# Second attention on the 64x64 blocks of each sequence, in halves of the partitions

## What was changed

The scores are formed for one sequence at a time, 64 keys by 64 queries. The even sequence of a tile goes to partitions 0 to 63, the odd one to 64 to 127, so a tile takes 64 columns of PSUM where it took 128. Mask and masked scores shrink to 64 columns. The product with the values is done per sequence on its half of the partitions. The mask in the constants shrinks too (642 to 578 columns). The order lists of all four engines are written anew, with the same pieces in them.

```diff
--- before
+++ after
@@ C_TAB @@
- ... "decay": (514, 128)}
-C_COLS = 642
+ ... "decay": (514, 64)}
+C_COLS = 578
@@ PE_ORDER, DVE_ORDER, ACT_ORDER, POOL_ORDER @@
...
@@ -135,7 +134,7 @@
         v1q, v2q = sb("v1q", [P, F], BF16), sb("v2q", [P, FC, D], BF16)
         rows = sb("rows", [P, R_COLS])
         tg = sb("tg", [P, 4])
-        ggamma, gbeta, gb2, maskg = sb("ggamma", [P, D]), sb("gbeta", [P, D]), sb("gb2", [P, D]), sb("maskg", [P, P])
+        ggamma, gbeta, gb2, maskg = sb("ggamma", [P, D]), sb("gbeta", [P, D]), sb("gb2", [P, D]), sb("maskg", [P, L])
         ones, ident16 = sb("ones", [P, P]), sb("ident16", [P, P], FP16)
         scrap = sb("scrap", [P, 1])
         mhalf, phalf = sb("mhalf", [P, 4]), sb("phalf", [P, 4])
@@ -167,7 +166,7 @@
         xn1, xnT, xnTb = ring("xn1_", 2, [P, T, D]), ring("xnT", 2, [P, GT]), ring("xnTb", 2, [P, GT])
         hT = ring("hT", 2, [P, FC, GT])
         u, x2 = ring("u", 2, [P, T, D]), ring("x2_", 4, [P, T, D])
-        x2T, qq, q1, s1 = ring("x2T", 2, [P, GT]), ring("qq", 2, [P, 2, GT]), ring("q1_", 2, [P, GT]), ring("s1_", 2, [P, T, P])
+        x2T, qq, q1, s1 = ring("x2T", 2, [P, GT]), ring("qq", 2, [P, 2, GT]), ring("q1_", 2, [P, GT]), ring("s1_", 2, [P, T, L])
         x3, x3b = ring("x3_", 3, [P, T, D]), ring("x3b", 3, [P, T, D])
         xc, t4 = ring("xc", 2, [P, T, D]), ring("t4_", 2, [P, T, D], FP16)
         small = {n: ring(n, 2, [P, T]) for n in ("amax0", "qf0", "deq0", "amax1", "ms", "deq1")}
@@ -441,15 +440,20 @@
             def c_s(g):
                 pe.wait_ge(q1_ready, g + 1)
                 pe.wait_ge(k1_ready, g + 1)
-                for t in range(T):
-                    m = mm(bC[:, 0, tile(t)], k1[g][:, tile(t)], q1[g % 2][:, tile(t)])
+
+                for t in range(T):
+                    for par in range(2):
+                        c = slice(t * P + L * par, t * P + L * par + L)
+                        m = mm(bC[L * par:L * par + L, 0, t * L:(t + 1) * L], k1[g][:, c], q1[g % 2][:, c])
                 m.then_inc(s1_done, 1)
 
             def c_o(g):
                 pe.wait_ge(s1_ready, g + 1)
                 pe.wait_ge(v1_ready, g + 1)
                 for t in range(T):
-                    m = mm(bC[:, 0, tile(t)], s1[g % 2][:, t, :], v1[g][:, t, :])
+                    for par in range(2):
+                        rows_ = slice(L * par, L * par + L)
+                        m = mm(bC[rows_, 0, tile(t)], s1[g % 2][rows_, t, :], v1[g][rows_, t, :])
                 m.then_inc(o1_done, 1)
 
             def d_t4(g):
@@ -652,8 +656,8 @@
             def c_mask(g):
                 dve.wait_ge(s1_done, g + 1)
                 dve.wait_ge(maskg_ready, 1)
-                V.tensor_tensor(s1[g % 2][:, :, :], bC[:, 0, 0:GT].rearrange("p (t l) -> p t l", t=T),
-                                maskg[:, :].unsqueeze(1).broadcast_to([P, T, P]), ALU.mult).then_inc(s1_ready, 1)
+                V.tensor_tensor(s1[g % 2][:, :, :], bC[:, 0, 0:T * L].rearrange("p (t l) -> p t l", t=T),
+                                maskg[:, :].unsqueeze(1).broadcast_to([P, T, L]), ALU.mult).then_inc(s1_ready, 1)
 
             def c_x3(g):
                 dve.wait_ge(o1_done, g + 1)
@@ -1027,9 +1031,8 @@
     put = {"id": np.eye(P), "center": np.eye(P) - 1.0 / P,
            "qc": np.repeat(np.cos(angle) * scale, 2, 0), "qs": sign * np.repeat(np.sin(angle) * scale, 2, 0),
            "kc": np.repeat(np.cos(angle) / scale, 2, 0), "ks": sign * np.repeat(np.sin(angle) / scale, 2, 0)}
-    diff = np.arange(P)[None, :] - np.arange(P)[:, None]
-    same = (np.arange(P)[None, :] // L) == (np.arange(P)[:, None] // L)
-    put["decay"] = np.where(same & (diff >= 0), 0.96875 ** np.maximum(diff, 0), 0.0)
+    diff = np.arange(L)[None, :] - np.arange(P)[:, None] % L
+    put["decay"] = np.where(diff >= 0, 0.96875 ** np.maximum(diff, 0), 0.0)
     odd = ((np.arange(P) // HD) % 2)[:, None]
     put["even"], put["odd"] = 1 - odd, odd
     for name, a in put.items():
```

More of the change, by code:

```diff
@@ L32 @@
 C_TAB = {"center": (0, 128), "id": (128, 128), "even": (256, 1), "odd": (257, 1), "qc": (258, 64), "qs": (322, 64),
-         "kc": (386, 64), "ks": (450, 64), "decay": (514, 128)}
-C_COLS = 642
+         "kc": (386, 64), "ks": (450, 64), "decay": (514, 64)}
+C_COLS = 578
 C_CENTER, C_FIRST = 128, 258
```

## The computation

```python
x = x + jnp.tanh(g_xattn[1]) * _L1_xattn_ref(_layernorm(x), ctx_1024, ctx_1024, Wq, Wk, Wv)

def _L1_xattn_ref(q, k, v, Wq, Wk, Wv):
    qh = _xpos(q @ Wq)
    kh = _xpos(k @ Wk, inverse_scale=True)
    vh = v @ Wv
    mask = where(i - j >= 0, 0.96875 ** (i - j), 0)      # 64 x 64
    scores = jnp.einsum('bld,bmd->blm', qh, kh) * mask[None, :, :]   # b: 32 sequences
    return scores @ vh
```

## Baseline

| | |
|---|---|
| time, median of 3 | 148.81 us (148.53 to 149.47) |
| profiled execution, time | 149.34 us |
| profiled execution, span | 147.5 us |
| mean granted TensorE clock | 0.996 |
| busy: TensorE, VectorE, ScalarE, GpSimd | 92%, 81%, 72%, 60% |
| chain that ended last: TensorE, GpSimd, issue, VectorE | 60%, 17%, 13%, 4% |

### Profiler output for the unedited kernel

The page is one execution under the profiler, slowest core; times in us unless marked ns, Lnnn a source line. Parts: engine busy times, 40 slices in busy tenths (PEclk is TensorE's granted clock), DMA queues, the critical chain, the costliest instruction groups (busy, mean ns, idle before and its releaser), DMA issues.

```text
span 147.5 us, 4003 instructions
## 1 busy us (share of the span) xinstructions
PE 135.4 (92%) x1284; PEld 114.4 (78%) x1284; DVE 120.0 (81%) x414; ACT 106.1 (72%) x254; POOL 88.0 (60%) x160
## 2 busy tenths in 40 slices
PE   4899999999999999999999999999998988676873
PEld 4579877888879979868987798799896877465652
DVE  0209384399999679999988999999899999999972
ACT  0447777699248855988989999999995862826961
POOL 3100098266649465818557887496788586876450
PEclk9999999999999999999999999999999999999998
DMA  4999800000000000000001000000000010001102
GB/s 117 240 383 415 343 0 0 7 0 2 4 0 2 0 4 0 4 2 0 0 7 36 0 0 27 15 4 0 2 34 7 2 36 0 2 4 36 36 2 71
DMA packets 4628, 6.81 MB, mean 46 GB/s; under 512 B 768, under 2 KB 3200, under 8 KB 4608
## 3 DMA queue, kind: packets, MB, share of 16 engines
q1 hardware_dynamic: 3456, 5.57, 10.5%
q10 hardware_dynamic: 1152, 0.99, 2.3%
HBM read 5.51 MB, written 1.05 MB: 44 GB/s over the span
## 4 chain that ended last, share of the span: by engine, by line
PE 60%; POOL 17%; issue 13%; DVE 4%; ACTq 2%; ACT 1%; POOLq 1%; DVEq 0%
PE bankB L276 16%; PE bankS L276 14%; PE bankK L276 10%; PE bankC L276 7%; PE bankD L276 6%; PE bankS L376 4%; POOL t_rstd L948 3%; POOL t_t L1007 3%; POOL t_t L1001 2%; POOL t_tr L970 2%; POOL t_x3b L1013 2%; POOL t_tr L965 1%; POOL t_q L990 1%; PE bankB L283 1%; PE bankC L283 1%
## 5 line engine op out<-in xcount | busy, mean ns | idle before, releaser
L948 POOL TENSOR_TENSOR t_rstd<-t_mv,t_mhalf 128x2 f32<-128x2 f32 x32 | 22.3, 703 | 15.1 <-DVE t_mv L517 14.5
L510 DVE BATCH_NORM_STATS2 t_stats<-t_x 128x6 f32<-128x128 f32 x64 | 14.7, 276 | 6.9 <-DMA t_x<-in_x 6.1
L979 POOL TENSOR_TENSOR t_x<-t_att,t_x 128x256 f32<-128x256 f32 x8 | 5.8, 730 | 20.0 <-DVE t_att L602 20.0
L276 PE MATMUL bankB<-t_w,t_hT 128*128 128x128 f32 x128 | 17.1, 277 | 0.0
L276 PEld LDWEIGHTS bankB<-t_w,t_hT 128*128 128x128 f32 x128 | 15.8, 192 | 0.7 <-issue 0.3
L862 ACT ACTIVATE t_hT<-bankB,t_b 128x256 f32<-128x256 f32 x32 | 13.1, 473 | 4.1 <-PE bankB L276 4.0
L276 PE MATMUL bankB<-t_xnT,t_w 128*128 128x256 f32 x64 | 15.7, 388 | 0.0
L276 PEld LDWEIGHTS bankS<-t_vbd,t_probT 128*64 128x64 f32 x256 | 11.9, 137 | 2.3 <-issue 1.2
L583 DVE TENSOR_REDUCE t_mx<-bankS 128x8 f32<-128x512 f32 x16 | 10.2, 680 | 4.0 <-PE bankS L276 4.0
L276 PE MATMUL bankS<-t_vbd,t_probT 128*64 128x34 f32 x256 | 13.3, 227 | 0.0
L276 PEld LDWEIGHTS bankB<-t_xnT,t_w 128*128 128x128 f32 x64 | 11.7, 190 | 2.0 <-issue 0.5
(11 more groups left out here) (130 smaller groups left out, 366.9 us busy)
## 6 DMA issues: line engine op xcount, KB each, us to landing
out<-t_res SPq DMA_DIRECT2D x8, 128.0 KB, 1.7
t_ctx<-in_ctxT SPq DMA_DIRECT2D x1, 640.0 KB, 8.1
t_xT<-in_xT SPq DMA_DIRECT2D x1, 640.0 KB, 9.0
t_x<-in_x SPq DMA_DIRECT2D x1, 640.0 KB, 10.0
t_w<-in_w SPq DMA_DIRECT2D x2, 256.0 KB, 7.0
t_rows<-in_rows ACTq DMA_DIRECT2D x1, 448.0 KB, 7.2
t_watt<-in_watt SPq DMA_DIRECT2D x2, 128.0 KB, 4.9
t_ctx<-in_ctxT SPq DMA_DIRECT2D x1, 256.0 KB, 5.3
```

What stands on the lines that cost most here:

```text
L276: return nc.tensor.matmul(out_, lhsT, rhs, start=start, stop=stop)
L510: m = V.bn_stats(stats[:, n, g % 2, t, 0:6], src[:, t, :])
L948: Q.tensor_tensor(rstd[n][g][:, :].unsqueeze(2), mv[n][g][:, :, 1:2], mhalf[:, 0:T].unsqueeze(2), ALU.pow).then_inc(root_ready[n], 1)
```

## On the chip

The kernel now needs 1.7% more time.

The changed kernel took 151.02 us (median of 4 runs, 150.76 to 152.56) against 148.67 us: 1.0173 times as long, 95% interval 1.0091 to 1.0255. It is slower. Ratios are formed from undisturbed runs alone, so a ratio need not be the quotient of two medians.

What follows compares the result with a forecast made beforehand. Up to about 93 us the chain of waits was taken to run almost wholly on TensorE, with VectorE close behind. 148.8 us less 0.2 (TensorE) and 0.6 (VectorE) gave 148.0 us, range 145.8 to 150.4.

Steps and rivals of the forecast that it cites:

- the new order of the four lists: Reordering of all four engines' instruction streams: sign not given by the profile, allowed 1.5 us either way, nothing in the sum.
- the small blocks: Smaller scores, mask and value product: 0.2 us off for TensorE and 0.6 us off for VectorE in the sum.
- VectorE's saving: Mask on VectorE, 256 to 128 elements: 0.14 us less for each of eight groups, 1.1 us in all.
- About half of that should show: Of the 1.1 us saved by the smaller mask on VectorE, about half was to reach the end time.
- the value product: TensorE's product with the values as 8 half-row multiplications: expected 0.45 us, against 0.50 before and 0.88 one after the other.
- 32-row products of the first attention: Model for the value product on TensorE: 16 took 0.64 us, 0.040 each, taken to show that blocks on different rows overlap.
- the scores: TensorE's scores as 8 multiplications of 64 columns instead of 4 of 128: expected to stay at about 0.44 us.
- The products that served as their model: Model for the scores: 16 narrow multiplications of the first attention with 64-column weights, 0.84 us, 0.053 each.
- The way to the slow side: Value-product halves don't overlap, adding eight times 0.38 us to full TensorE, and the new order holds VectorE up: 151 us.

## Afterwards

### Why the prediction was wrong

The changed kernel takes 151.02 us where the kernel before took 148.67 (1.0173 times as long; 1.0198 in a second measurement). The prediction was 148.0 us, with 150.4 us as its upper bound. Two terms of its sum failed, by about as much each: the new order of the four lists, which was left out of the sum, and the small blocks, which were to save 0.8 us.

**The step that failed first: the new order was put at 1.5 us either way, and so at nothing in the sum.** It is the main cause of the slowdown. With the old large blocks and the new lists alone the kernel took 1.0104 times as long as before (1.0060 to 1.0148), about 1.5 us more, at the edge of what was allowed. In the profiles the loss lies in front of the last group's feed-forward normalisation on VectorE. It starts at 122.84 us before and at 124.73 us in the changed kernel, and from there to the last computing piece it is 21.9 us in both. Up to it VectorE has the same pieces in both orders; with only the lists new it was idle 3.6 us more and its instructions took 1.7 us less. Counted from the second group's maximum, which takes off the different starts of the executions, the new lists cost 1.4 us with the large blocks (102.31 and 103.69 us) and 1.5 us with the small ones (102.85 and 104.35 us). Which pieces are at fault stays open, since each of the four mixtures of the two orders showed waits or losses at its own seam; the slowest took 1.0498.

**The second: the small blocks were to give 0.8 us and cost about 0.4.** With the small blocks and the old lists the kernel took 1.003 times as long as before (1.0001 to 1.0060). So they come out slightly bad instead of good. Blocks and order together, 1.5 and 0.4 us, leave 0.6 to 0.9 us of the measured 2.6 to 2.9 (1.0173 and 1.0198 on 148.67) without a term; the interval of the first measurement takes that in. Its place may be the start: in the changed kernel's two profiles VectorE waits 1.0 and 0.7 us for a load of the input right ahead of the second group's maximum, which no trace with the old start shows. No run tried this alone.

**Part of the second: VectorE's saving was counted by half.** The mask fell from 409 to 286 ns, 0.12 us a group where 0.14 was expected. "About half of that should show" failed: none did. With small blocks and old lists VectorE was busy 1.64 us less up to the last normalisation, and yet it took 0.5 us longer from the second group's maximum to there. The saving turned into idle time. The likely reason, read from the traces and not tried by itself, is that TensorE, busy for 29.7 of 30 us in the steady stretch, feeds VectorE and got nothing shorter.

**Part of the second, mis-sized: the value product.** It was expected at 0.45 us for eight products of 64 rows and takes 0.58 us (0.50 before). One after the other they would take 0.88 us by the price of a full-width product, an estimate from four in 0.44 us, so the halves do overlap, but not wholly. The model, 32-row products of the first attention (16 in 0.64 us), was too kind. The Trainium skill, TensorEngine Tiling (Array Packing), Overview, gives the two-fold speedup for a dimension of 64 only as "up to"; the trace, with 0.88 us made 0.58, agrees with that.

**Part of the second, overlooked: what comes behind a small block.** Full-width transposes took 0.44 us behind the large value product and 0.59 us behind the halves, in the same order. The Trainium skill, TensorEngine Tiling (Array Packing), Key Properties, says that changing the tiling mode drains TensorE; the 0.15 us agrees, though no run here separates a drain from another cost. With the value product alone in halves the kernel took 1.0043 times as long as before (1.0015 to 1.0070), about 0.6 us. So the longer product and what it does to its neighbour are enough to turn the blocks from good to slightly bad.

**Right in size: the scores** as eight narrow products were put at about 0.44 us; they take 0.38 to 0.45 us, though part of the gain is given back behind them. The products that served as their model have the same 64-column weights but move 34 columns and not 64, so the match is in part luck. The way to the slow side named 151 us, which came, but by another sum: it had 3 us for value products that don't overlap and no price for the order.

### What to carry to other kernels

A written-out order of a software-pipelined kernel is a change of its own: swap it alone, with the old code under the new lists and the new code under the old ones, before giving its time to anything else. Find the piece from which the rest of the time is constant (here 21.9 us from the last group's normalisation) and one near the start, and count busy and idle time of the engine between them, since two executions can differ by 0.7 us before the second group is under way; a saving that returns as idle time on that engine is not a gain. Look also at what a new order puts behind a load. Price a smaller matmul tile together with the instruction behind it, not by its own row.

### What was not expected of the hardware

- Eight f32 products of 64 rows by 64 columns, moving 128 columns, on opposite quarters of the array, took 0.58 us; 16 of 32 rows by 64 columns, moving as many, took 0.64 us. At 0.11 us for each alone (an estimate from four full-width ones in 0.44 us) they would be 0.88 and 1.76 us, so the overlap of the larger blocks is far weaker.
- The transposes behind small blocks cost 0.15 us more (0.44 to 0.59 us for four), and eight behind the small scores took 1.02 us where they took 0.87 behind the large ones in the same new order; products with 64-column weights behind the halves cost nothing more (1.36 us both times).
- In a mixed order whose seam left TensorE idle for 3.2 us, up to 106.8 us, the granted clock was 0.50 of full speed (1.2 of 2.4 GHz) between 107.2 and 110 us, in the middle of full work, and 1.00 again from 111 us. Between 90 and 120 us that is a mean of 0.94, where the kernel before has 1.00.
